# A state space of 32 sequence tiles, reordered as a software pipeline over four tiles

### What does this kernel compute?

```python
ln = layernorm without parameters
x = x + 0.5 * stack(ln(x))
x = x + ssm(ln(x))            # the part that the change rewrites
x = x + 0.5 * stack(ln(x))

def ssm(x):                   # 4 sequences of 1024 rows in the original grouping
    h = (x - mu) * rsqrt(var + 1e-6) * ln_w + ln_b     # a second norm, on a normed input
    z, xs, B, C, dt = split(h @ W_in)                  # 512, 512, 32, 32, 8 columns
    xs, B, C = silu(xs), rope(silu(B)), rope(silu(C))
    dt = softplus(dt + dt_bias)                        # max(v, 0) + log1p(exp(-|v|))
    a = dt * -exp(A_log)
    # per chunk: Yd = ((C B^T) * exp(segsum(a))) @ (xs * dt)
    # state = exp(sum a) * state + B^T (decay * xs * dt); Yo = (C @ state) * exp(cumsum a)
    y = (Yd + Yo + xs * D) * silu(z)
    y = y * rsqrt(mean(y * y) + 1e-6) * rms_w
    return x + y @ W_out
```

### What was edited?

In the state space each step now handles four tiles: m (state, sums, gating), x = m + 1 (projections, decays), y = m + 2 (B, C and dt), w = m + 3 (transposition and split of the input), and finishes the output of m - 1. Every engine has an order of its own for these parts, and the loop has no tail at the group's end; three shortened steps fill it. The links of log1p stand apart, with other work between them, and log1p has five coefficients. The second norm's root comes from the first's variance on GpSimd. The input plus its norm is now one affine operation per tile on ScalarE, from a second load of the input. The normed output of a group is made in the next one. In the attention stacks the value projection (and its copy out on ScalarE, moved likewise) stands before the feed-forward products in steps of even j.

```diff
-LOG1P_TERMS = 8
+LOG1P = (0.3333333775020336, 0.19999444175365352, 0.14308298434240144, 0.10715369605841989, 0.1214478218527638)
...
+                sp.wait_ge(S["m_hn"], START + 2)
+                sp.dma_start(u_in[:], rowtiles(src, QUAD, QW)).then_inc(S["m_loaded"], 16)
+                sp.wait_ge(S["m_out"], START + 1)
+                sp.dma_start(xsum, rowtiles(src, 0, QW)).then_inc(S["m_xres"], 16)
                 with sp.Fori(0, QUADS) as q:
                     following = ((q + 1) & (QUADS - 1)) * QUAD
-                    sp.wait_ge(S["m_xsum"], START + q + 1)
+                    second = ((q + 2) & (QUADS - 1)) * QUAD
+                    sp.wait_ge(S["m_bmul"], START + 4 * q + 4)
                     settle()
-                    sp.dma_start(u_in[:], rowtiles(src, following, QW)).then_inc(S["m_loaded"], 16)
-                    sp.wait_ge(S["m_bmul"], START + 4 * q + 4)
                     sp.dma_start(rope_raw[:].rearrange("p w a b c -> p w (a b c)")[:, :, 0:2 * D_STATE],
                                  t["m_rope"][bass.ds(following, QUAD), :].rearrange("(t p) c -> p t c", p=P)).then_inc(S["m_tab"], 16)
-                    sp.wait_ge(S["m_out"], START + 4 * q + 4)
-                    sp.dma_start(rowtiles(t["m_out"], q * QUAD, QW), xsum).then_inc(S["m_out_stored"], 16)
-                    sp.wait_ge(S["m_u0"], START + q + 1)
+                    sp.wait_ge(S["m_hn"], START + 2 * q + 4)
+                    settle()
+                    sp.dma_start(u_in[:], rowtiles(src, second, QW)).then_inc(S["m_loaded"], 16)
+                    sp.wait_ge(S["m_out"], START + 4 * q + 5)
+                    settle()
+                    sp.dma_start(rowtiles(t["m_out"], q * QUAD, QW), xo).then_inc(S["m_out_stored"], 16)
+                    sp.dma_start(xsum, rowtiles(src, following, QW)).then_inc(S["m_xres"], 16)
+                    sp.wait_ge(S["m_u0"], START + q + 2)
+                    settle()
                     for h in range(2):
...
                 spread_rinv()
                 if j % 2 == 0:
                     weigh()
+                    project(x, 2, S_BANK[3][:], "v_proj")
                 if ffn:
                     if j == 0:
                         pe.wait_ge(S["rest_ready"], START + 3 * (2 * b + ((i - 1) >> 3)) + 2)
                     hidden_chunk(f, c0 + 1)
                 if j % 2:
                     weigh()
-                project(x, 2, S_BANK[3][:], "v_proj")
+                    project(x, 2, S_BANK[3][:], "v_proj")
                 transpose_qk(x, 1)
                 transpose_qk(x, 0)
                 if ffn:
...
+                def step(q, j):
+                    m = 4 * q + j
+                    x, y, w = m + 1, m + 2, m + 3
+                    if live(x):
+                        project_x(x, (j + 1) % QW)
+                        project_z(x, (j + 1) % QW)
+                    if live(m):
+                        state_out(m)
+                    if live(x):
+                        transpose_bc(x, (j + 1) % QW)
+                    if live(m):
+                        weighted_sum(m)
+                        state_update(m, j)
+                        transpose_y(m - 1)
+                        pe.wait_ge(S["m_t2"], START + m + 1)
+                    if live(y):
+                        project_bcdt(y, (j + 2) % QW)
+                    if live(x):
+                        sums(x, (j + 1) % 2)
+                        segment_sums(x, w)
+                    if live(m):
+                        out_project(m - 1)
+                    if live(x):
+                        pe.wait_ge(S["m_L"], START + x + 1)
+                    if live(w):
+                        transpose_h(w, (j + 3) % QW, 2 * q + (2, 3, 3, 4)[j])
+                for j in (1, 2, 3):
...
+                def sums_out(x, s):
+                    act.wait_ge(S["m_misc"], START + x + 1)
+                    A(ex[s], TP[1][:, 3 * P:3 * P + 3 * NH], ACT.Exp).then_inc(S["m_ex"], 1)
+                def input_sum(q):
+                    act.wait_ge(S["m_xres"], START + 16 * (q + 1))
+                    act.wait_ge(S["m_affine"], START + q + 1)
+                    for tt in range(QW):
+                        ins = A(xsum[:, tt, :], xsum[:, tt, :], ACT.Identity, bias=x_affine[:, 1, tt:tt + 1], scale=x_affine[:, 0, tt:tt + 1])
+                    ins.then_inc(S["m_xsum"], 1)
+                def square(m):
+                    act.wait_ge(S["m_y2"], START + m + 1)
+                    A(ysq[:], y2, ACT.Square, accum_out=ssum).then_inc(S["m_sq"], 1)
+                def step(q, j):
+                    m = 4 * q + j
+                    x, y, w = m + 1, m + 2, m + 3
+                    if live(x):
+                        gate_x(x)
+                        gate_z(x)
+                    if j == 1 and live(m):
+                        input_sum(q)
+                    if live(m):
+                        yT_high(m - 1)
+                    if live(y):
+                        bc_gate(y)
+                    if live(x):
+                        sums_out(x, (j + 1) % 2)
+                    if live(y):
+                        dt_magnitude(y)
+                        dt_exp(y)
+                    if live(x):
+                        decays(x, (j + 1) % 2)
+                    if live(w):
+                        h_part(w, mhf, None)
+                    if live(m):
+                        square(m)
+                    if live(w):
+                        h_part(w, mh[0][:, (j + 3) % QW], "m_hT_hi")
+                for j in (1, 2, 3):
+                    step(-1, j)
                 with act.Fori(0, QUADS) as q:
                     for j in range(QW):
-                        m = 4 * q + j
-                        x = m + 1
...
+                def input_stats(g):
+                    dve.wait_ge(S["m_loaded"], START + 16 * (g + 1))
+                    dve.wait_ge(S["m_affine"], START + g)
                     for tt in range(QW):
-                        ins = V_.bn_stats(stats[:, tt // 2, tt % 2, :], src[:, tt, :])
+                        ins = V_.bn_stats(stats[:, tt // 2, tt % 2, :], u_in[:, tt, :])
                     ins.then_inc(S["m_stats"], 1)
-                    dve.wait_ge(S["m_stats"], START + n)
+                    dve.wait_ge(S["m_stats"], START + g + 1)
                     V_.memset(gap[:, OT:OT + 1], 0.0)
                     for tt in range(QW):
-                        ins = V_.bn_aggr(mmv[:, which, tt, :], stats[:, tt // 2, tt % 2, :])
+                        ins = V_.bn_aggr(mmv[:, 0, tt, :], stats[:, tt // 2, tt % 2, :])
                     ins.then_inc(S["m_mv"], 1)
-                def normalise(dst, src, which, done):
-                    for tt in range(QW):
-                        ins = V_.tensor_scalar(dst[:, tt, :], src[:, tt, :], mmv[:, which, tt, 0:1], mrs[:, which, tt:tt + 1],
+                def input_norms(g, half):
+                    dve.wait_ge(S["m_rstd"], START + g + 1)
+                    for tt in (2 * half, 2 * half + 1):
+                        ins = V_.tensor_scalar(hm[:, tt, :], u_in[:, tt, :], mmv[:, 0, tt, 0:1], mrs[:, 1, tt:tt + 1],
                                                ALU.subtract, ALU.mult)
-                    ins.then_inc(S[done], 1)
...
-                def first_norm(g):
-                    dve.wait_ge(S["m_rstd"], START + 2 * g + 1)
-                    dve.wait_ge(S["m_xsum"], START + g)
-                    normalise(xln, u_in, 0, "m_xln")
-                    dve.wait_ge(S["m_xln"], START + g + 1)
-                    norm_stats(2 * g + 2, xln, 1)
-                def second_norm(g):
-                    dve.wait_ge(S["m_rstd"], START + 2 * g + 2)
-                    normalise(hm, xln, 1, "m_hn")
...
+                def dt_horner(x, n):
+                    dt_wait(x, (9, 7, 6, 5)[n])
+                    V_.scalar_tensor_tensor(p_, p_, LOG1P[n], s2_, ALU.add, ALU.mult).then_inc(S["m_dchain"], 1)
+                def dt_log(x):
+                    dt_wait(x, 10)
+                    V_.scalar_tensor_tensor(p_, p_, 1.0, s_, ALU.add, ALU.mult).then_inc(S["m_dchain"], 1)
+                def dt_clip(x):
+                    dt_wait(x, 7)
+                    V_.tensor_scalar(d_, v_, 0.0, None, ALU.max).then_inc(S["m_dchain"], 1)
+                def dt_out(x, s):
+                    dt_wait(x, 11)
+                    V_.scalar_tensor_tensor(dt_[s], p_, 2.0, d_, ALU.mult, ALU.add).then_inc(S["m_dchain"], 1)
+                def rate_out(x, s):
+                    dt_wait(x, 12)
+                    T(a_[s], dt_[s], mp[:, NEGA:NEGA + NH], ALU.mult).then_inc(S["m_a"], 1)
...
+                def between(q, j):
+                    if j == 0:
+                        input_norms(q + 1, 0)
+                    if j == 2:
+                        dve.wait_ge(S["m_hT_psum"], START + (4 * q + 4 if live(q) else 0))
+                        input_norms(q + 1, 1)
+                    if j == 3:
```

(192 more changed lines are left out.)

359 lines of the change are left out of this document (163 added, 196 removed).

### What does the profiler show before the change?

One profiled execution on the slowest core, in us unless ns is written; L12 is line 12 of the kernel. 1 busy time (PEld: TensorE's weight loads), 2 busy tenths in 40 slices (PEclk: granted clock), 3 DMA queues, 4 the chain that ended last, 5 costly groups with the idle time before them and its releaser, 6 DMA issues.

```text
span 3390.4 us, 75262 instructions
## 1 busy us (share of the span) xinstructions
PE 3059.8 (90%) x22910; PEld 2614.1 (77%) x22910; DVE 2515.0 (74%) x7637; ACT 2187.1 (65%) x5195; POOL 1899.6 (56%) x1954
## 2 busy tenths in 40 slices
PE   1899999999999999488888885999999999999998
PEld 1688888888888888365555664888888888888887
DVE  3777777777777777378888886777777777777775
ACT  1587777777787778223222234777778777777875
POOL 1566666655666556344555444566666565666665
PEclk9999999999999999778878777999999999999999
DMA  6211111111111111200100003111111110111111
GB/s 184 65 35 38 35 39 36 34 34 34 34 34 38 40 34 37 65 4 26 32 20 20 22 20 129 34 35 37 34 34 37 34 40 28 41 38 34 40 34 44
DMA packets 176986, 138.38 MB, mean 41 GB/s; under 512 B 27411, under 2 KB 173606, under 8 KB 176934
## 3 DMA queue, kind: packets, MB, share of 16 engines
q1 hardware_dynamic: 170544, 136.95, 13.0%
q10 hardware_dynamic: 6390, 0.81, 0.2%
HBM read 83.17 MB, written 46.14 MB: 38 GB/s over the span
## 4 chain that ended last, share of the span: by engine, by line
PE 53%; DVE 19%; ACT 14%; issue 9%; DMA 2%; POOL 2%; SPq 1%; DVEq 0%; ACTq 0%; POOLq 0%; PEldq 0%
PE SC L476 11%; PE TP L476 10%; PE QK L476 8%; ACT probs L941 6%; PE OB L642 4%; PE VB L476 3%; PE OB L476 3%; DVE by_sin L1158 2%; DVE sq_sums L1170 2%; PE SC L610 2%; ACT L941 2%; PE TP L610 2%; PE SC L618 2%; PE TP L618 2%; PE QK L496 2%
## 5 line engine op out<-in xcount | busy, mean ns | idle before, releaser
L941 ACT ACTIVATE probs<-probs,neg_maxima 128x256 f32<-128x256 f32 x1024 | 506.9, 497 | 37.3 <-DVE neg_maxima L1241 35.8
L1677 POOL TENSOR_TENSOR gg_lo<-gf,gg_hi 128x256 fp32r<-128x256 f32 x320 | 235.6, 736 | 335.5 <-ACT gg_hi L928 335.5
L476 PE MATMUL SC<-hT_hi,w_hi 128*128 128x256 f32 x1024 | 296.6, 290 | 27.7 <-DVE hT_lo L1208 27.7
L1216 DVE SCALAR_TENSOR_TENSOR gf<-SC,small,gl 128x256 f32<-128x256 f32 x256 | 117.9, 478 | 229.0 <-ACT gl L921 229.0
L476 PE MATMUL SC<-hT_lo,w_hi 128*128 128x256 f32 x1024 | 285.9, 279 | 0.0
L476 PE MATMUL SC<-hT_hi,w_lo 128*128 128x256 f32 x1024 | 285.5, 279 | 0.0
L642 PE MATMUL OB<-pT,V 128*64 128x128 f32 x4096 | 253.1, 277 | 24.4 <-ACT pT L948 24.4
L1643 POOL TENSOR_TENSOR inv_norm<-sq_sums_clipped,halfpow 128x8 f32<-128x8 f32 x130 | 214.0, 1646 | 100.1 <-DVE sq_sums_clipped L1173 97.8
L642 PEld LDWEIGHTS OB<-pT,V 128*64 128x64 f32 x4096 | 222.2, 137 | 48.7 <-ACT pT L948 40.7
L921 ACT ACTIVATE gl<-SC,small 128x256 f32<-128x256 f32 x256 | 121.6, 475 | 195.8 <-PE SC L476 195.1
L476 PEld LDWEIGHTS SC<-hT_hi,w_hi 128*128 128x128 f32 x1024 | 192.5, 188 | 41.3 <-issue 34.5
(11 more groups left out here) (269 smaller groups left out, 11035.9 us busy)
## 6 DMA issues: line engine op xcount, KB each, us to landing
u_in<-u_dram SPq DMA_DIRECT2D x136, 128.0 KB, 2.1
u_dram<-x SPq DMA_DIRECT2D x64, 256.0 KB, 2.1
u_shift<-u_dram SPq DMA_DIRECT2D x136, 64.0 KB, 2.4
rope_raw<-in_rope SPq DMA_DIRECT2D x136, 64.0 KB, 2.1
xres<-in_x SPq DMA_DIRECT2D x32, 256.0 KB, 2.7
mid<-xres SPq DMA_DIRECT2D x32, 256.0 KB, 2.2
xres<-mid SPq DMA_DIRECT2D x32, 256.0 KB, 2.7
out<-xres SPq DMA_DIRECT2D x32, 256.0 KB, 2.1
```

What stands on the lines that cost most here:

```text
L476: ins = nc.tensor.matmul(out, left[a], right[c], start=(first and n == 0), stop=(last and n == 2))
L941: ins = nc.scalar.activation(probs[:, hp, hh, :], probs[:, hp, hh, :], ACT.Exp, bias=neg_maxima[:, h:h + 1], scale=-1.0, accum_out=rowsum[ ...
L1216: V_.scalar_tensor_tensor(gf[rows_, c % 2, :], S_BANK[c % 3][rows_, o:o + 2 * P], small[rows_, B1A + c:B1A + c + 1], gl[rows_, c % 2, :], ...
L1677: G.tensor_tensor(gg[1][:, c, :], gf[:, c % 2, :], gg[0][:, c, :].bitcast(F32), ALU.subtract).then_inc(S["gg_ready"], 1)
```

### How long did it take before?

| | |
|---|---|
| median of 3 runs | 3393.85 us (3390.98 to 3396.46) |
| profiled execution, its span | 3392.3 us, 3390.4 us |
| PE busy | 3059.8 us (90%) |
| DVE busy | 2515.0 us (74%) |
| ACT busy | 2187.1 us (65%) |
| POOL busy | 1899.6 us (56%) |
| chain that ended last | PE 53%, DVE 19%, ACT 14%, issue 9% |

### Did it help?

Faster: a run takes 3.0% less time than it did.

The changed kernel takes 3294.12 us (median of 4 runs, 3278.16 to 3305.56), the kernel before 3394.45 us: a ratio of 0.970, 95% interval 0.9679 to 0.9722, 100 us less. The runs of before lie within 5.5 us of each other, those of the changed kernel within 27 us. The profiled execution after is the slowest of the four, with a span of 3303.7 us.

What follows compares the result with a forecast made beforehand. VectorE was taken to bound the state space: 61.8 us of work a group falls to 56.7, at 92% busy 61.6 us a group, 11.7 less, 94 us over eight groups; predicted 3300 us, range 3262 to 3340 us.

Steps and rivals of the forecast that it cites:

- VectorE bounds the old loop, and the end of a group is a serial stretch: State space before: VectorE busy 84%, 61.8 of 73 us a group; group's end in a row from 1752.90 to 1760.2 us.
- The polynomial loses three links a tile: Logarithm's chain on VectorE in the state space: three links fewer per tile, 0.195 us each, 2.3 us a group.
- The second normalisation's pass: State space, VectorE: one pass over the data per group goes, sized by the output's 1.38 us; statistics, 1.41 us, go too.
- VectorE keeps 56.7 us of work a group: State space: about 56.7 us of VectorE work a group left from 61.8 us, after statistics, one pass and three links go.
- VectorE stays the bound and gets 92% busy, 61.6 us a group: State space: new order fills VectorE's waits; at 92% busy a group takes 61.6 us, 11.7 less, 94 us over eight groups.
- No gain from the fill: The shortened steps that fill the state space's loop: nothing was given for them in the forecast.
- The moved value projection is worth little: Attention stacks, every second step: the move changes little as TensorE is 98% busy there; 10 us allowed either way.
- The way to the other side, TensorE granted a mean of 0.70: State space: waits only move, clock averages 0.70, tiles take 1.8 us more, some 3450 us; slower by over 0.2%: 0.05.

### Why was the forecast right, and which of its steps were not?

The time was forecast as 3300 us (3262 to 3340) and came to 3294 us. The main cause of the gain has two parts, both measured. **Less VectorE work**: in the old order, with only the shorter log1p and without the second normalisation, the kernel took 3342.9 us against 3393.1 us, 50 us less. **The new order** brings the other 49 us down to 3294.1 us; in it, the tile that crosses a group's end takes 14.05 us at the higher clock level where it took 22.9 us in the old order (21.55 us with less work), where output, statistics, root, normalisation and the next input's sum no longer follow one another. Of the 10.3 us by which a group at the higher clock level is shorter than one of the old order with less work (68.3 - 58.0), that tile has 7.5 and the one behind it 2.2. With all of the old VectorE work put back, the order alone gave 3354.9 us, 38 us less, so each part is worth some 11 us more when the other is there. A clock as good as the changed kernel's is not the gain by itself: the old order with filler products on TensorE was granted 0.88 in place of 0.81 and took 3405.8 us.

Point by point:

- *VectorE bounds the old loop, and the end of a group is a serial stretch.* Right. Removing VectorE work in the old order shortened its loop by 5.2 us a group, where 5.1 us had been forecast for the work, and filler work on TensorE paid nothing.
- *The polynomial loses three links a tile.* Wrong count: there were six inner links and there are four, so two are gone, 2 x 0.195 x 4 = 1.6 us a group and not 2.3. The second normalisation's pass had been given 1.38 us a group, the time of the output's pass; its four instructions added up to 2.35 us (18.8 us over the loop). The two errors cancel in part.
- *VectorE keeps 56.7 us of work a group.* Missed: over the loop it is busy for 390.5 / 8 = 48.8 us a group. The sum took the durations of before as work. Two things were in them that a new order removes. Part was, by the traces, waiting for GpSimd: over the loop the split of the input fell from 47.6 to 13.6 us and x times dt from 46.6 to 21.9 us, while the input's normalisation rose from 12.9 to 48.1 us (403 to 1503 ns each), which leaves 23.5 us less. And operations of VectorE, small ones for the most part, now overlap one another for 27 us more. Taking out the work in the old order lowered VectorE's busy time over the loop from 492.2 to 457.0 us; the order lowered it to 390.5 us, half of that by shorter durations (506.1 to 472.9 us) and half by overlap (49 to 82 us).
- *VectorE stays the bound and gets 92% busy, 61.6 us a group.* Half wrong in the mechanism, near in the number. VectorE is 77% busy and TensorE 94% over the loop. In a stretch granted 0.97 they are 86% and 93% busy, and neither bounds the tile alone: TensorE waits 0.55 to 1.17 us a tile for VectorE ahead of the weighted sum, and with 4 of 12 projection products left out this wait grew by the 0.9 us that they took. A group takes 58.0 us at the higher clock level, and 508.3 / 8 = 63.5 us on average in the profiled execution, as many tiles run at 19.9 us while the clock changes within them. The forecast priced a lower clock only as its way to the other side; that the new loop would have two gaits, and that they decide its last 43 us, was not seen. With three unread products issued in TensorE's wait, the clock stayed at 1.00 and the kernel took 3250.9 us.
- *No gain from the fill.* Missed by some 8 us: the stretch from the weights' conversion to the first segment sums takes 26.5 us, 34.1 before.
- *The moved value projection is worth little.* Right as far as one run shows: with it at its old place the state space's weights are converted at 1416.5 us, with the move at 1416.2 us, and profiles with the same first stack differ by 3 to 5 us in this.
- *The way to the other side, TensorE granted a mean of 0.70.* It did not happen on the whole, where the mean rose from 0.81 to 0.88, but it happened in single stretches of 63.5 us (0.68 and 0.76); there tiles take some 20 us and a group up to 72.9 us, as long as before the change (71.8 to 75.0 us).

The forecast for the total thus held in part by luck, by two errors against each other: VectorE's load fell about two and a half times as far as reckoned (from 61.5 to 48.8 us a group, 12.7 in place of 5.1 us), and the mutual waiting of TensorE and VectorE, with the lower clock, gave part of that back.

The clock's part is shown by two further kernels in the new order. With 4 of 12 projection products a tile left out, TensorE waited 1.86 us a tile ahead of the weighted sum in place of 0.94 us, ran at 1.2 GHz for 6.8 us of every 17.07 us tile, and the kernel took 3350.7 us, 57 us more. With three unread products added in that wait the clock stood at 2.4 GHz over the whole loop, and the kernel was 43 us faster than the changed one. The page "TensorE: Matmul & The Clock Gate" of the Trainium skill says under "What's actually happening" that the throttled clock is the default and activity releases it, and under "A second HAM failure mode: psum-queue depth-cycling" that frequent short idle times between groups of products make the clock oscillate. Both runs agree with that rule: in the first the clock fell and rose within each tile, in the second it did not fall.

What stays open: why the changed kernel falls into the slow gait at some groups and leaves it at others. That VectorE's long operations wait for GpSimd was read from the traces and not tried by an experiment, nor was the half of the gain that comes with the order divided by runs among its parts: the rearranged steps, the spaced links of the logarithm, and the input's sum that went from GpSimd to ScalarE. What the old order takes at a clock of 1.00 is not known either.

### What carries over to other kernels?

Before durations are added up as an engine's work, compare an operation's longest, median and shortest time for one shape: a 128x256 operation at 1258 ns that elsewhere takes 426 ns was probably waiting for another engine, and a new order may free it or move the wait. Where the bound is to pass to TensorE, look for gaps of about a microsecond that recur in every tile, and read the time at each clock level apart; leaving out work on such an engine can cost time (57 us here), and unread products in a gap can save it (43 us here; in the old order they saved nothing). Before leaving out work, ask whether the engine already waits right behind it: then the saving turns into waiting. A spread of runs that grows with a change (5.5 to 27 us here) is a sign that the kernel has more than one gait.

### What did the runs show of the hardware that was not expected?

- Taking 4 of the 12 projection products of 128x512 a tile from TensorE made the kernel 57 us slower (3294.1 to 3350.7 us), and adding three made it 43 us faster (3250.9 us), with the granted clock over the loop at 0.79 and 1.00, against 0.88.
- The clock and the loop can lock into one another: 17.07 us a tile, 6.8 us of it at 1.2 GHz and the rest at 2.4 GHz, for 28 tiles on end. Within a tile it fell during a wait of TensorE of about 2 us (1.46 to 2.07 us by the tile's place in its group).
- Two normalisations of 128x256 on VectorE, 403 ns each when alone, took 2.96 us while GpSimd ran three products one after another, and ended 0.15 us after the third and 0.01 us after the fourth had started.
